# Head products and takes moved later in an attention pipeline, a bias folded into a matmul, and unread products in more places

## The diff under test

In the attention pipeline: POOL's products start with 2 ahead of the pipeline instead of 4, and two are made in each of passes 0 to 6 instead of 0 to 5; the half products are reduced from pass -1 on and until pass 7, instead of from -2 until 6; maxima, sums and outputs of the attention over heads come one or two passes later; the spread of the sums, their inverse and the division come one or two steps later. In the front of the last part, the bias of the up projection becomes a 65th row of its weights, met by a row of ones that the bias of the down projection makes, and the matmul with one row per tile of tokens goes. Unread products are added: 2 in each of steps 2 to 5 of pass -1, 2 in each of steps 0 to 3 of pass 6, 6 before steps 3 and 6 of each sequence's gated experts, and 3 + 2 + 2 in the front.

```diff
--- before.py
+++ after.py
@@ -669,9 +669,9 @@
                                     if u == 1 and c < HEAD_QUARTETS:
-                                        product(4 + 2 * c)
+                                        product(2 + 2 * c)
                                 if c < HEAD_QUARTETS:
-                                    product(5 + 2 * c)
+                                    product(3 + 2 * c)
@@ -713,7 +713,7 @@
                                 pool.wait_ge(sg["l2_v"], len(PAIR))
-                                for m in range(4):
+                                for m in range(2):
                                     product(m)
@@ -822,7 +822,7 @@
                                         shift(c + 1)
-                                    if u == (2 if tag == "l1" else 3):
+                                    if u == (2 if tag == "l1" else 5):
                                         divide(c - 1)
@@ -1086,17 +1086,17 @@
                                     take(*TAKE_STEP[c, u])
-                                if (c, u) == (0, 1):
+                                if (c, u) == (2, 1):
                                     head_maxima(0)
-                                if (c, u) == (1, 1):
+                                if (c, u) == (3, 1):
                                     head_sums(0)
-                                if (c, u) == (3, 1):
+                                if (c, u) == (4, 1):
                                     head_maxima(1)
-                                if (c, u) == (4, 1):
+                                if (c, u) == (5, 1):
                                     head_sums(1)
-                                if (c, u) == (5, 1):
+                                if (c, u) == (6, 1):
                                     head_outputs(0)
-                                if (c, u) == (7, 1):
+                                if (c, u) == (8, 1):
                                     head_outputs(1)
@@ -1473,7 +1473,7 @@
                                         take_values(c - 1)
-                                    if tag == "l2" and u == 2:
+                                    if tag == "l2" and u == 3:
                                         invert(c - 1)
@@ -1582,9 +1582,9 @@
                             def beside(c, u):
-                                if (c, u) == (0, 3):
+                                if (c, u) == (2, 3):
                                     head_exponents(0)
-                                if (c, u) == (4, 0):
+                                if (c, u) == (5, 0):
                                     head_exponents(1)
@@ -1656,8 +1656,8 @@
                                 act.wait_ge(sg["f_down_mm"], q + 1)
-                                act.activation(ht_dt[q][0:64], pb(q, 0)[0:64], ACT.Identity,
-                                               bias=W["l3f_bd"][0:64, 0:1]).then_inc(sg["f_dt"], 1)
+                                act.activation(ht_dt[q][0:65], pb(q, 0)[0:65], ACT.Identity,
+                                               bias=W["l3f_bd"][0:65, 0:1]).then_inc(sg["f_dt"], 1)
                             for q in PAIR:
@@ -1698,12 +1698,12 @@
                     def _(pe):
-                        def keep_busy(into, *paces):
+                        def keep_busy(into, *paces, products=BUSY):
                                     pe.wait_ge(sg[signal], value)
-                                for _ in range(BUSY):
+                                for _ in range(products):
                                     pe.matmul(into, ident_b, ident_b.unsqueeze(1).broadcast_to([P, NT, P]), start=True,
@@ -1771,6 +1771,8 @@
                                 s = slot("scores_t", c, u)
+                                if tag == "l2" and c == QUARTETS - 2 and u < 4:
+                                    keep_busy(s[:, 0], (None, 0), products=2)
                                 at = 0
@@ -1885,7 +1887,7 @@
                                         values(c - 1, 2)
-                                    elif u == 2:
+                                    elif u == 3:
                                         spread_sums(c - 1)
@@ -2155,7 +2157,8 @@
                             def beside(c, u):
-                                pass
+                                if c == -1 and u >= 2:
+                                    keep_busy(bank[6], (None, 0), products=2)
                             twin_attention("l2", row_sets, of_value, beside)
@@ -2166,9 +2169,11 @@
-                        def expert_step(q, e, tag, weights):
+                        def expert_step(q, e, tag, weights, busy=False):
+                            if busy:
+                                keep_busy(pb(1, 0), (None, 0))
                             if e < NE2:
@@ -2292,17 +2297,17 @@
                                 turn(q, B[q], "f_b", q + 1, "f_turn")
+                            keep_busy(pb(1, 3), (None, 0), products=3)
                             for q in PAIR:
                                 pe.wait_ge(sg["f_f"], q + 1)
-                                pe.matmul(pb(q, 0)[0:64], W["l3f_wd"], F[q][:, PAD:], start=True,
+                                pe.matmul(pb(q, 0)[0:65], W["l3f_wd"], F[q][:, PAD:], start=True,
                                           stop=True).then_inc(sg["f_down_mm"], 1)
                                 tokens_by(q, 1, W["l3f_wq"], D).then_inc(sg["f_q_mm"], 1)
+                                keep_busy(pb(1, 3), (None, 0), products=2)
                                 pe.wait_ge(sg["f_dt"], q + 1)
                                     o = pb3(q, 2 + t // 2, 2)[:, t % 2]
-                                    pe.matmul(o, ht_dt[q][0:64, t * P:(t + 1) * P], W["l3f_wup"], start=True, stop=False,
-                                              skip_group_check=True)
-                                    pe.matmul(o, W["ones"][0:1, :], W["l3f_bup"], start=False, stop=True,
+                                    pe.matmul(o, ht_dt[q][0:65, t * P:(t + 1) * P], W["l3f_wup"], start=True, stop=True,
                                               skip_group_check=True).then_inc(sg["f_kv_mm"], 1)
@@ -2333,7 +2338,7 @@
                                 for e in steps:
-                                    expert_step(q, e, "f", W["l3f_we"])
+                                    expert_step(q, e, "f", W["l3f_we"], with_experts and e in (3, 6))
@@ -2373,12 +2378,11 @@
 BUSY = 6
-HEAD_QUARTETS = 6
-TAKE_STEP = {(-2, 3): (0, 0), (-2, 4): (0, 1), (-1, 0): (1, 0), (-1, 1): (1, 1), (-1, 2): (2, 0), (-1, 3): (2, 1),
-             (-1, 5): (3, 0), (0, 0): (3, 1)}
+HEAD_QUARTETS = 7
+TAKE_STEP = {(-1, 1): (0, 0), (-1, 2): (0, 1), (-1, 4): (1, 0), (0, 0): (1, 1)}
 for c_ in range(HEAD_QUARTETS):
-    TAKE_STEP[c_ + 1, 0], TAKE_STEP[c_ + 1, 2] = (4 + 2 * c_, 0), (4 + 2 * c_, 1)
-    TAKE_STEP[c_ + 1, 4], TAKE_STEP[c_ + 1, 5] = (5 + 2 * c_, 0), (5 + 2 * c_, 1)
+    TAKE_STEP[c_ + 1, 0], TAKE_STEP[c_ + 1, 2] = (2 + 2 * c_, 0), (2 + 2 * c_, 1)
+    TAKE_STEP[c_ + 1, 4], TAKE_STEP[c_ + 1, 5] = (3 + 2 * c_, 0), (3 + 2 * c_, 1)
 STATE_BANK = ((4, 5, 4), (6, 7, 5))
@@ -2519,10 +2523,11 @@
     a["l3f_wq"], a["l3f_bq"] = g["L3_ffn_Wq"], rows(g["L3_ffn_bq"])
-    a["l3f_wd"], a["l3f_bd"] = g["L3_ffn_Wdown"], g["L3_ffn_bdown"].reshape(-1, 1)
-    a["l3f_wup"] = g["L3_ffn_Wup"].reshape(64, H, 2, DH).transpose(0, 2, 1, 3).reshape(64, 2 * D)
-    a["l3f_bup"] = g["L3_ffn_bup"].reshape(H, 2, DH).transpose(1, 0, 2).reshape(1, 2 * D)
+    a["l3f_wd"] = np.concatenate([g["L3_ffn_Wdown"], np.zeros((D, 1), np.float32)], 1)
+    a["l3f_bd"] = np.concatenate([g["L3_ffn_bdown"], np.ones(1, np.float32)]).reshape(-1, 1)
+    up = np.concatenate([g["L3_ffn_Wup"], g["L3_ffn_bup"].reshape(1, -1)])
+    a["l3f_wup"] = up.reshape(65, H, 2, DH).transpose(0, 2, 1, 3).reshape(65, 2 * D)
     a["l3f_wo"], a["l3f_bo"] = g["L3_ffn_Wo"], rows(g["L3_ffn_bo"])
     a["l3f_we"] = g["L3_ffn_We"].transpose(1, 0, 2).reshape(D, -1)
```

## The computation

```python
# layer 2 attention: 16 heads of 8, causal
att = jnp.einsum('bhqd,bhkd->bhqk', q, k) / scale
att = jnp.where(causal[None, None], att, -jnp.inf)
att = jax.nn.softmax(att, axis=-1)
y = jnp.einsum('bhqk,bhkd->bhqd', att, v)
...
# layer 3 ffn: attention over the 16 heads of each token, then 8 experts, all of them summed by a gate
h = _rmsnorm(x, gamma1)
q = (h @ Wq + bq).reshape(b, t, H, HD)
kv = ((h @ Wdown + bdown) @ Wup + bup).reshape(b, t, H, 2 * HD)
k, v = jnp.split(kv, 2, axis=-1)
att = jnp.einsum('bthd,btgd->bthg', q, k) / np.sqrt(HD).astype(np.float32)
att = jax.nn.softmax(att, axis=-1)
out = jnp.einsum('bthg,btgd->bthd', att, v).reshape(b, t, D)
x = x + (out @ Wo + bo)
h2 = _rmsnorm(x, gamma2)
gate = jax.nn.softmax(h2 @ Wg + bg, axis=-1)
combined = jnp.einsum('btd,edf,bte->btf', h2, We, gate)
return x + combined
```

## Baseline

| | before |
| --- | --- |
| median of 3, us (lowest to highest) | 6226.53 (6223.85 to 6252.25) |
| the profiled execution, us | 6226.76 |
| its span, us | 6225.1 |
| granted TensorE clock, mean of the span | 0.85 |

### Its profile

How to read it: one execution, slowest core, us unless ns; L and a number is a source line. 1 busy time by engine, 2 the same in 40 slices (tenths; PEclk the granted TensorE clock), 3 DMA queues, 4 the chain that set the end, 5 groups by cost and what they waited for, 6 DMA issues and landing times. The chain is left out here.

```text
span 6225.1 us, 97489 instructions
## 1 busy us (share of the span) xinstructions
PE 4892.1 (79%) x37288; PEld 2827.5 (45%) x37288; DVE 3746.1 (60%) x11081; ACT 1857.1 (30%) x2829; POOL 2169.2 (35%) x2704
## 2 busy tenths in 40 slices
PE   5979797978889796868778778687787787877873
PEld 3454545454535453533544435435344354353442
DVE  3555555555555564547666675576666756756665
ACT  2434242424333333323123232231232322312320
POOL 1313131313131324446144252261442523614425
PEclk9989898989989898987788878778888787877885
DMA  4000000000000001640000000000000000000000
GB/s 141 7 16 8 16 8 15 11 12 11 12 15 8 15 9 53 215 136 6 10 18 3 15 12 6 17 7 10 18 3 15 11 7 18 5 12 16 3 15 4
DMA packets 141920, 146.71 MB, mean 24 GB/s; under 512 B 31262, under 2 KB 126048, under 8 KB 141048
## 3 DMA queue, kind: packets, MB, share of 16 engines
q1 hardware_dynamic: 114280, 93.48, 5.1%
q0 software_dynamic: 18432, 37.79, 1.9%
q10 hardware_dynamic: 8736, 8.91, 0.4%
HBM read 69.64 MB, written 62.59 MB: 21 GB/s over the span
## 5 line engine op out<-in xcount | busy, mean ns | idle before, releaser
L792 DVE CUSTOM_DVE_ANT_0 twin<-twin,w_mask_row 128x512 f32<-128x512 f32 (+3 forms) x2048 | 954.1, 521 | 390.8 <-PE twin L1761 388.7
L1761 PE MATMUL twin<-arena 32*128 32x128 f32 (+3 forms) x4096 | 848.9, 541 | 56.6 <-DVE arena L792 28.8
L1779 PE MATMUL twin<-arena 32*128 32x128 f32 (+3 forms) x4096 | 811.7, 518 | 41.1 <-DVE arena L792 39.7
L1707 PE MATMUL twin<-w_ident_b 128*128 128x512 bf16 x1536 | 453.3, 449 | 373.6 <-DVE mv L752 160.2
L1435 ACT ACTIVATE arena<-twin 128x768 f32<-128x768 f32 (+1 forms) x544 | 477.7, 882 | 712.2 <-PE twin L1790 387.5
L1779 PEld LDWEIGHTS twin<-arena 32*128 32x128 f32 x4096 | 373.7, 211 | 497.7 <-issue 277.3
L695 POOL TENSOR_SCALAR ve<-mv 128x4 f32<-128x4 f32 x128 | 27.4, 214 | 1483.4 <-DVE mv L752 1482.8
L1761 PEld LDWEIGHTS twin<-arena 32*128 32x128 f32 x4096 | 379.3, 217 | 232.4 <-issue 127.5
L321 POOL DMA_INDIRECT got<-sorted_y,back x288 | 280.6, 974 | 536.9 <-ACT ring L1641 285.6
L1707 PEld LDWEIGHTS twin<-w_ident_b 128*128 128x128 bf16 x1536 | 157.1, 112 | 644.0 <-DVE mv L752 182.3
L313 POOL DMA_INDIRECT sorted_x<-got,w_mo_first_slots x288 | 281.6, 978 | 454.9 <-DVE ring L866 285.4
(11 more groups left out here) (442 smaller groups left out, 10140.0 us busy)
## 6 DMA issues: line engine op xcount, KB each, us to landing
sorted_y<-arena SPq DMA_DIRECT2D x96, 256.0 KB, 2.9
sorted_x<-zeros ACTq DMA_DIRECT2D x2, 4096.0 KB, 20.0
a<-sorted_x SPq DMA_DIRECT2D x64, 128.0 KB
b<-sorted_x SPq DMA_DIRECT2D x64, 128.0 KB, 2.8
hres<-sorted_x SPq DMA_DIRECT2D x64, 128.0 KB
sorted_x<-got,w_mo_first_slots POOLq DMA_INDIRECT x288
got<-sorted_y,back POOLq DMA_INDIRECT x288, 2.5
x_out<-w_l_w SPq DMA_DIRECT2D x18, 256.0 KB, 2.3
```

The source lines that it names most:

```text
L792: last = dve.tensor_tensor_reduce(s[:, e, at:at + w], s[:, e, at:at + w], W["mask_row"][:, T - w:T], -1.0, 3e38, ALU.add, ALU.min, into)
L1707: pe.matmul(into, ident_b, ident_b.unsqueeze(1).broadcast_to([P, NT, P]), start=True, stop=True, skip_group_check=True)
L1761: last = pe.matmul(s[:, e, at:at + w], queries[r, P * i:P * (i + 1)], keys[r, 0:w], start=(at == 0), stop=True, skip_group_check=True)
L1779: last = pe.matmul(s[:, e, at:at + w], keys[r, P * m:P * (m + 1)], queries[r, P * m:T], start=(at == 0), stop=(tag == "l2"), skip_group_ch ...
```

## A guess before measuring

It took DVE to bound the attention's maxima, POOL its tail, and PE at half clock the front and experts; -6 + 4 + 1 (unread products) - 8 + 0 = -9 us an iteration, -72 in 8, so 6155 us, range 6095 to 6215.

## Measured

New time over old: 0.9758, so faster.

| | before | after |
| --- | --- | --- |
| median, us (lowest to highest, 4 runs each) | 6239.39 (6223.85 to 6252.54) | 6088.5 (6076.23 to 6099.78) |
| ratio, 95% interval | | 0.9758, 0.9731 to 0.9785 |
| span of the profiled execution, us | 6225.1 | 6098.2 |
| granted TensorE clock, mean of the span | 0.850 | 0.872 |

What follows compares the result with a forecast made beforehand.

Steps and rivals of the forecast that it cites:

- Front: Front at 3590, PE full at clock 0.50: bias matmuls leave, 8.7 us busy; unread products may lift the clock; -8 us.
- Maxima stretch of the attention: Attention while maxima are taken, DVE setting the pace: half takes leave, two product waits go; -6 us an iteration.
- four half takes: In the attention's maxima part: four half takes of 1225 ns move to pass 7, where DVE had little work.
- The later spread moves nothing: In the attention: spreading the sums later was claimed to have no effect on time.
- DVE sets the pace: In the attention while maxima are taken: DVE is the limit, busy 9.97 of 10 us.
- Tail of the attention: Attention tail at 3350: two products in pass 6, about 14 us on POOL instead of 8.6; +4 us an iteration.
- Gated experts: Experts at 3420: 24 unread products cost 11 us, waits absorb some 4, faster clock repays; 0, least certain term.
- as much again or more: Gated experts: about 15 us at half clock turned to full would give back the unread products' cost or more.
- The strongest way to the other side: Second loop: clock falls as before, 24 products cost 7 us net; about +3 us an iteration, 6253 us; slower: 0.08.
- -8 and -4: Gains the opposing case set against its 7, 5.4 and 3 us costs, for about +3 us an iteration.

## Review

### Why the prediction was right in its direction and short in its size

The main cause of the measured 151 us is the bias that moved into a 65th row of the up projection's weights, so that the matmuls with one row went: alone it took 97 us off the kernel (6232.4 to 6135.5 us). It shortened the front of the last part by 12.2 us an iteration, where the changed kernel lost 12.4 of its 18.6. Point by point, in us an iteration of the second loop, of which there are 8. The front is the time from the down projection to the last copy of keys and values; the maxima stretch is the part of layer 2's attention in which VectorE takes the maxima, the tail what follows up to the last value product.

**Front, predicted -8, measured -12.4.** The prediction took the 8.7 busy us of the bias matmuls as what would go and treated the half clock of the stretch as given, to be mended a little by unread products. That step failed. The half clock came with the bias matmuls themselves. They contract over one row. With the same number of them in the same place over 128 rows, 127 of them zeros, the stretch from the down projection to the last up matmul fell from 19.2 to 14.0 us and its time at half clock from 11.4 to none. Taking them out as well brought it to 8.2 us. So 5.2 us are the clock and 5.9 the work, and 1.2 more came behind it, where the last bias matmul stood. The unread products had no part: alone they left the stretch at 18.5 us, and with the 65th row it is 8.0 us with them and 8.2 without. The Trainium skill, "TensorE: Matmul & The Clock Gate", What's actually happening, says that the clock is set by how busy the engine has been lately. In the kernel before, the 10 us from 3590 to 3600 us stood at 0.50 with TensorE busy for 10.00 of them and for 9.71 of the 10 us ahead, so busy time as the profile counts it did not keep the clock up here; the measurement decides. The Trainium skill, the same page, Why this matters for your kernels, says that a single matmul over 32 rows takes the same time as one over 128. The trace agrees, down to one row: the shortest bias matmul took 374 ns with one row and 379 ns with 128.

**Maxima stretch of the attention, predicted -6, measured -15.2.** One term was short and one was set to nothing. The short one: of VectorE's work, 10.4 us left the stretch (109.8 to 99.4 busy), not the 4.9 us of four half takes alone. In durations of the instructions, which overlap a little and add up to 11.5, the four takes are 4.9, as forecast; 2.9 are the subtraction of the head maxima, which had waited for a product on POOL (last section); 2.5 are the first sequence's output division, which the prediction passed over; 0.7 is a division that moved with the later spread; the rest is small. The one set to nothing ("The later spread moves nothing") is the second step that failed. The spread of the sums one step later, with its inverse and the division, alone took 8.3 us off this stretch, with VectorE's busy time nearly unchanged (109.4) and 16.5 us less at half clock, and 61 us off the kernel (6232.4 to 6171.6). "DVE sets the pace" hid that VectorE still was idle 12.8 us an iteration in this stretch, for scores that TensorE, held at the spread, issued late.

**Tail of the attention, predicted +4, measured +8.6 and 1.3 behind it.** The mechanism was right: POOL's products now stand before the masks of the last quartets. The size was short. The prediction let two products fill the idle time of one quartet, 14 us instead of 8.6, and counted 4 of these 5.4 us. POOL's work in the tail grew by 13.3 us (11.6 to 24.9), of it 11.2 for three products there instead of one, and its idle time shrank only from 11.1 to 6.4, which leaves the 8.6. The tail's time at half clock grew with it, from 9.1 to 16.9 us; how much of the growth is the clock isn't known. With this growth the new order of work gives back what it gains once the spread is later: taken back out of the changed kernel, it left the attention 0.8 us shorter and the kernel at 6080.0 us against 6088.5, a difference too small to be told from none. The two parts overlap: alone they gave 10.4 and 8.3 us in the maxima stretch, together with the unread products 15.2.

**Gated experts, predicted 0, measured -3.9.** 24 unread products took the clock there to full (14.8 to 0.5 us at half clock) and more than paid for themselves. The prediction had that balance in its text, with "as much again or more", and set it to nothing. But 2.1 to 2.4 us less also appeared with the order or the spread alone, which don't touch this stretch, so only the rest is surely theirs. What they bring besides is evenness: in the three kernels that have them the first half took 29.0 us in 20 of 21 iterations, in the others between 28.4 and 33.4.

**The strongest way to the other side** (clock as before, products as pure cost) did not come: the clock rose in the experts and the front both. Its sum set -8 and -4 against the costs, where the forecast had -8 for the front and -6 for the maxima stretch, and gave no reason for the difference.

**What the forecast left out:** untouched stretches moved, the scan up to the down projection by +2.4. It appears in part with the unread products alone (+1.9) and the later spread alone (+1.1). With it goes 3.2 us more at half clock. That it is the clock's changes that fall elsewhere is argued, not shown.

The parts measured alone give more than the whole: the order of work 0.9935 of the time before, the later spread 0.9916, the 65th row 0.9867, the unread products 0.9955, product 0.968, and together 0.9758. In the attention they gave -2.6, -7.4, -1.2 and -4.0 us an iteration alone and -5.3 together.

### What to carry to other kernels

A bias added by a matmul with one row cost more here than its own time: TensorE was busy with it and its clock still fell, for it and for its neighbours (5.2 us of 19.2 an iteration). Put the bias as one more row into the matmul before it where rows are free. In a pipeline whose pace an engine sets, look at that engine's remaining idle time and at what the engine that feeds it stands waiting for. Here that wait one step later, alone, was worth 61 us, and 10 us an iteration of work moved behind the busy stretch, alone, 48. And work moved to a pipeline's end needs the engine to be free there in time of its other duty, here POOL's masks.

### What the runs showed of the hardware

The granted clock fell to 0.50, its lower level of 1.2 GHz, with TensorE busy 10.00 of 10 us, under matmuls that contract over one row and alternate with matmuls over 64, and stayed at 1.00 with the same number over 128 rows in place of the one (11.4 us at half clock an iteration against 0.0). Where between 1 and 128 rows that changes wasn't tried.

VectorE's subtraction of the head maxima, two operands in SBUF, took 2840 ns in the median before and 1226 after, for the same 1024 elements. Source line before, and after:

```profile
L1378 DVE TENSOR_TENSOR w_mo_wgu<-w_mo_wgu x18: 1224/2840/3843, 2827.1 to 6122.9; 128x1024 f32<-128x1024 f32 x18
```

```profile
L1378 DVE TENSOR_TENSOR w_mo_wgu<-w_mo_wgu x18: 1224/1226/2441, 2874.2 to 6000.1; 128x1024 f32<-128x1024 f32 x18
```

With the old order back in the changed kernel its median was 3045 ns. What decides is whether a product of POOL is under way when it starts. In the traces of all eight kernels, 112 of the 144 subtractions started under one, and each of them ended 1.08 to 1.81 us after that product's end; the other 32 took 1224 to 1236 ns. The Trainium skill, "SBUF — State Buffer", SBUF: two separate sides, says that a VectorE instruction with two inputs in SBUF and a GpSimd one that reads SBUF shut each other out for the whole instruction. The traces agree: VectorE's subtraction ran after the product and not beside it.
